# A conditioned residual RNN: a counted threshold for the states, seeds in two parts, and output transposes behind two steps

**Profiler page.** One profiled execution on the slowest core, in us unless ns is written; L12 is line 12 of the kernel. 1 busy time (PEld: TensorE's weight loads), 2 busy tenths in 40 slices (PEclk: granted clock), 3 DMA queues, 4 the chain that ended last, 5 costly groups with the idle time before them and its releaser, 6 DMA issues.

```text
span 369.3 us, 41741 instructions
## 1 busy us (share of the span) xinstructions
PE 354.0 (96%) x19103; PEld 237.9 (64%) x19103; DVE 96.4 (26%) x434; ACT 155.3 (42%) x1027; POOL 2.7 (1%) x12
## 2 busy tenths in 40 slices
PE   6989999999999999999999999999999999999995
PEld 4667666666666666666666666666666666666663
DVE  2302312322331331232232223223223312312321
ACT  2223444444444444444444444444444444444442
POOL 2000000000000000000000000000000000000000
PEclk9999999999999999999999999999999999999998
DMA  3000000000000000000000000000000000000000
GB/s 102 11 4 8 15 14 9 12 14 14 7 14 14 8 13 14 13 8 14 14 7 14 14 8 14 14 12 9 14 14 7 14 14 8 14 14 14 7 7 14
DMA packets 5523, 5.16 MB, mean 14 GB/s; under 512 B 584, under 2 KB 5516, under 8 KB 5516
## 3 DMA queue, kind: packets, MB, share of 16 engines
q1 hardware_dynamic: 4700, 4.27, 4.0%
q10 hardware_dynamic: 816, 0.79, 0.6%
HBM read 2.95 MB, written 2.10 MB: 14 GB/s over the span
## 4 chain that ended last, share of the span: by engine, by line
PE 94%; issue 2%; DMA 1%; DVE 1%; POOLq 0%; ACT 0%; SPq 0%; DVEq 0%
PE z_all L226 59%; PE idle_ps L207 20%; PE lin_ps L226 5%; PE input_ps L226 5%; PE rows_ps L219 3%; PE rows_ps L213 3%; DMA x_rows<-in_x_dram 1%; POOLq L46 0%; ACT h_t L466 0%; DVE out_rows L382 0%; SPq L158 0%; DVE sum_t L369 0%; DVE z_all L378 0%; DVE xs_t L352 0%; DVE lin_t L407 0%
## 5 line engine op out<-in xcount | busy, mean ns | idle before, releaser
L226 PEld LDWEIGHTS z_all<-h_t,wh_sb 128*32 128x32 f32 x16384 | 197.1, 112 | 117.4 <-ACT h_t L466 88.7
L226 PE MATMUL z_all<-h_t,wh_sb 128*32 128x4 f32 x16384 | 241.0, 178 | 7.9 <-issue 2.4
L466 ACT ACTIVATE h_t<-z_all 128x4 f32<-128x4 f32 x1024 | 153.4, 174 | 207.2 <-PE z_all L226 206.7
L207 PE MATMUL idle_ps<-zeros 128*32 128x512 bf16 (+1 forms) x389 | 139.8, 360 | 0.0
L378 DVE TENSOR_TENSOR z_all<-input_ps,bias_t 128x64 f32<-128x64 f32 x66 | 15.2, 232 | 140.6 <-ACT h_t L466 139.4
L207 PEld LDWEIGHTS idle_ps<-zeros 128*32 128x32 bf16 x389 | 39.4, 101 | 0.0
L357 DVE TENSOR_TENSOR lin_t<-lin_ps,demod 128x128 f32<-128x128 f32 x32 | 9.3, 291 | 107.4 <-PE lin_ps L226 107.4
L226 PE MATMUL lin_ps<-xs_t,w_sb 128*32 128x64 f32 x1056 | 28.7, 228 | 0.0
L226 PE MATMUL input_ps<-x_next,wx_sb 128*32 128x64 f32 x1024 | 26.7, 223 | 0.0
L369 DVE TENSOR_TENSOR sum_t<-x_now,h_t 128x32 f32<-128x32 f32 x130 | 21.3, 203 | 5.2 <-issue 5.1
L226 PEld LDWEIGHTS lin_ps<-xs_t,w_sb 128*32 128x32 f32 x1056 | 19.8, 114 | 0.1
(11 more groups left out here) (34 smaller groups left out, 12.6 us busy)
## 6 DMA issues: line engine op xcount, KB each, us to landing
x_rows<-in_x_dram SPq DMA_DIRECT2D x33, 64.0 KB
out_dram<-out_rows SPq DMA_DIRECT2D x32, 64.0 KB
w_sb<-in_L_cond_weight_dram ACTq DMA_DIRECT2D x1, 256.0 KB, 2.9
wx_sb<-in_L_cond_Wx_dram ACTq DMA_DIRECT2D x1, 256.0 KB, 3.1
wh_sb<-in_L_cond_Wh_dram ACTq DMA_DIRECT2D x1, 256.0 KB, 3.0
cond_rows<-in_cond_dram SPq DMA_DIRECT2D x1, 4.0 KB
bias_t<-in_L_cond_b_dram SPq DMA_DIRECT2D x1, 1.0 KB, 3.3
```

What stands on the lines that cost most here:

```text
L207: nc.tensor.matmul(idle_ps[0:Q, 0:n], zeros[:, 0:Q], zeros[:, 0:n], start=True, stop=True, tile_position=(0, 0))
L226: last = nc.tensor.matmul(dst[Q * q:Q * (q + 1), :], weights[:, at:at + Q], moving, tile_position=(0, Q * q), **flags)
L466: nc.scalar.activation(h_t[:, half, B * s:B * (s + 1)], z_columns(s % 2, half, at, at + B), ACT.Tanh).then_inc(h_ready[half], 1)
```

**Timings so far.**

| what | value |
|---|---|
| time, median of 3 runs (lowest, highest) | 371.53 us (370.78, 372.49) |
| the profiled execution: time, span | 371.14 us, 369.3 us |
| TensorE matmuls, busy | 354.0 us, 96% of the span |
| ScalarE, busy | 155.3 us, 42% |
| VectorE, busy | 96.4 us, 26% |
| mean granted TensorE clock | 0.997 |
| one tanh activation, mean | 174 ns, x1024 |
| one seed write, mean | 232 ns, x66 |
| chain that ended last | PE 94%, issue 2%, the rest 4% |

**Task.**

```python
# x: (4, 512, 256), cond: (4, 256), the three weights: 256 x 256, all float32
def _L0_cond_ref(Efou, y, weight):
    ys = y * (1.0 / np.sqrt(256))
    d = jax.lax.rsqrt(jnp.einsum('bi,io->bo', ys * ys, weight * weight) + 1e-08)
    return jnp.einsum('bsi,io->bso', Efou * ys[:, None, :], weight) * d[:, None, :]

def _L1_cond_ref(x, h0, Wx, Wh, b):
    xp = jnp.einsum('ntd,dh->nth', x, Wx) + b
    def step(prev_h, xp_t):
        next_h = jnp.tanh(xp_t + prev_h @ Wh)
        return (next_h, next_h)
    _, hs = jax.lax.scan(step, h0, jnp.swapaxes(xp, 0, 1))
    return jnp.swapaxes(hs, 0, 1)

x = x + _L0_cond_ref(x, cond, weight)
out = x + _L1_cond_ref(x, cond, Wx, Wh, b)
```

**Modification.** The wait for the states compares with a register that is counted up by one after each step, where before each wait had `turn + s`. The seeds of a parity are written in two parts: slots 0 to 6 of the next block when steps 12 (even) and 13 (odd) are done, slot 7 when steps 0 and 1 of the next block are done. TensorE waits for them after the products of steps 13 and 14, and 1 and 2, in front of 256 columns of zeros (512 before). The wait for the odd seeds in step 1 is now behind the products of step 0. The output transposes of the two halves stand behind steps 7 and 8, where before both stood behind step 7. Ahead of the loop the energy products come before the transposes of x, and on VectorE the energies before x.

```diff
+SEED_FILL = 256
-OUT_TRANSPOSE = 7
+OUT_TRANSPOSE = (7, 8)
+LATE = 2
...
+    EARLY = SLOTS - LATE // 2
...
-            pe.wait_ge(x_first_loaded, DMA)
-            transpose_x(1)
             pe.wait_ge(ys_sq_ready, 1)
             pe.wait_ge(w0_sq_ready, HALVES)
...
             last.then_inc(energy_summed, 1)
+            pe.wait_ge(x_first_loaded, DMA)
+            transpose_x(1)
...
+            h_due = pe.alloc_register("h_due")
+            pe.reg_mov(h_due, 1)
...
-                        pe.wait_ge(h_ready[k], turn + s if s else turn)
+                        pe.wait_ge(h_ready[k], h_due)
...
+                pe.reg_add(h_due, h_due, 1)
+
+            pe.wait_ge(z_seeded[0], 1)
...
-                    if s < 2:
-                        pe.wait_ge(z_seeded[s], turn)
-                    recurrence(turn, s)
+                    recurrence(s)
                     if s == X_TRANSPOSE:
+                        pe.wait_ge(z_seeded[1], turn)
                         pe.wait_ge(x_loaded, turn + (DMA - 1))
...
+                    elif s in (1, 2):
+                        pe.wait_ge(z_last_seeded[(s - 1) % 2], turn + (L - 1))
+                        stream_zeros(SEED_FILL)
...
-                    elif s == OUT_TRANSPOSE:
-                        pe.wait_ge(sum_ready, turn + (HL - 1))
-                        stream_zeros(HALVES * N)
-                        transpose_out()
+                    elif s in OUT_TRANSPOSE:
+                        half = OUT_TRANSPOSE.index(s)
+                        if half == 0:
+                            pe.wait_ge(sum_ready, turn + (HL - 1))
+                            stream_zeros(N)
+                        last = transpose_out(half)
+                        if half == HALVES - 1:
+                            last.then_inc(out_transposed, 1)
+                    elif s in (L - 3, L - 2):
+                        pe.wait_ge(z_seeded[(s - 1) % 2], turn + L)
+                        stream_zeros(SEED_FILL)
...
-            take_x(1)
             dve.wait_ge(energy_summed, 1)
...
+            take_x(1)
...
             with turns(dve, 0, 1) as i:
+                for parity in range(2):
+                    states_written(i * L + parity + 2)
+                    seed(parity, EARLY, SLOTS).then_inc(z_last_seeded[parity], L)
                 dve.wait_ge(x2_kept, 2 * i + 1)
                 add_out(HL, L)
...
-                states_written(i * L + L)
-                seed(0, L)
-                states_written(i * L + L + 1)
-                seed(1, L)
+                for parity in range(2):
+                    states_written(i * L + L - 2 + parity)
+                    seed(parity, 0, EARLY).then_inc(z_seeded[parity], L)
```

More of the change, by code:

```diff
@@ L41, in build_cond_residual_rnn @@
     assert HALVES == 2 and D == HALVES * P and T == BLOCKS * L and BLOCKS >= 4 and N <= P
-    assert X_TRANSPOSE < LOAD_AT < LINEAR[0] and LINEAR[-1] < OUT_TRANSPOSE < HL < INPUT[0] and INPUT[-1] < L - 2
-    assert OUT_TRANSPOSE < STORE_AT
+    EARLY = SLOTS - LATE // 2
+    assert X_TRANSPOSE < LOAD_AT < LINEAR[0] and LINEAR[-1] < OUT_TRANSPOSE[0] and INPUT[-1] < L - 3
+    assert OUT_TRANSPOSE[-1] <= HL < INPUT[0] and OUT_TRANSPOSE[-1] < STORE_AT
     ctx = ExitStack()
@@ L123, in build_cond_residual_rnn @@
         z_seeded = [sem("z_even_seeded"), sem("z_odd_seeded")]
+        z_last_seeded = [sem("z_even_last_seeded"), sem("z_odd_last_seeded")]
         x_loaded = sem("x_loaded")
@@ L215, in transpose_x, with transpose_out @@
                 last.then_inc(x_transposed, 1)
[L217 to L221, removed]
+            def transpose_out(half):
+                return nc.tensor.transpose(out_ps[:, half * P:(half + 1) * P],
+                                           sum_t[:, half].rearrange("p b t -> p (b t)"), ident[:])
             def by_tiles(dst, weights, half, moving, **flags):
@@ L285, in _, with recurrence @@
             ORDERS = ([(0, 0), (0, 1), (1, 0), (1, 1)], [(0, 0), (1, 0), (0, 1), (1, 1)])
-            def recurrence(turn, s):
+            h_due = pe.alloc_register("h_due")
+            pe.reg_mov(h_due, 1)
+            def recurrence(s):
                 before = B * ((s - 1) % L)
@@ L336, in _ @@
             pe.wait_ge(sum_ready, HL * (2 * BLOCKS + 1))
-            transpose_out()
+            for half in range(HALVES):
+                last = transpose_out(half)
+            last.then_inc(out_transposed, 1)
         @block_ctx.vector
@@ L370, in add_out, with seed @@
                 last.then_inc(sum_ready, HL)
-            def seed(parity, count):
-                src = input_ps[:, 0:HALVES * N].rearrange("p (h b u v) -> p v h u b", h=HALVES, b=B, v=2)[:, parity]
+            def seed(parity, lo, hi):
+                src = input_ps[:, 0:HALVES * N].rearrange("p (h b u v) -> p v h u b", h=HALVES, b=B, v=2)
                 banks = z_all[:, parity * HALVES * BANK:(parity + 1) * HALVES * BANK]
@@ L376, in seed @@
                     .rearrange("p h (u b) -> p h u b", b=B)
-                every = bias_t[:].rearrange("p (h u b) -> p h u b", u=1, b=1).broadcast_to([P, HALVES, SLOTS, B])
-                nc.vector.tensor_tensor(dst, src, every, ALU.add).then_inc(z_seeded[parity], count)
+                every = bias_t[:].rearrange("p (h u b) -> p h u b", u=1, b=1)\
+                    .broadcast_to([P, HALVES, hi - lo, B])
+                return nc.vector.tensor_tensor(dst[:, :, lo:hi], src[:, parity, :, lo:hi], every, ALU.add)
             def copy_out(n):
@@ L412, in _ @@
             for parity in range(2):
-                seed(parity, 1)
+                seed(parity, 0, EARLY).then_inc(z_seeded[parity], 1)
             dve.wait_ge(lin_first_ready, HALVES)
@@ L438, in _ @@
                 dve.wait_ge(input_summed, i + 2)
-                states_written(i * L + L)
-                seed(0, L)
-                states_written(i * L + L + 1)
-                seed(1, L)
+                for parity in range(2):
+                    states_written(i * L + L - 2 + parity)
+                    seed(parity, 0, EARLY).then_inc(z_seeded[parity], L)
+            states_written(BLOCKS * L + 1)
             add_out(HL, L)
```

**Outcome.** New time over old: 1.162, so slower.

The changed kernel took 431.87 us (median of four executions, 429.76 to 432.57) against 371.17 us: a ratio of 1.162, 95% interval 1.157 to 1.167. Where a ratio stands beside a spread further down, it compares undisturbed executions, and the spread shows them all.

What follows compares the result with a forecast made beforehand. Each step was taken as a closed ring of weights and products, two half activations and the next products. Gains of 3.8 + 1.3 + 0.5 = 5.6 us, some given back, made 366.7 us, range 363.5 to 370.0.

Steps and rivals of the forecast that it cites:

- zeros in a step's gap: In each step's 0.2 us gap: nearly everything else hides there; shorter zeros were weighed only by whether they fit.
- The named way to slower: Steps 13 and 14: seed's write and shorter zeros do not fit, 6.4 us, giving 374 us; slower overall had chance 0.10.
- Output transposes: Steps 7 and 8: one transpose moves into the next step's gap, saving 0.12 us in 32 blocks, 3.8 us.
- The counted register: Wait ahead of each step's weight load: 0.05 us leave no room for an addition, so moving it gains 0.
- Seeds in two parts: Loop's end: loses the wait for the seeds and their late write, 0.04 of 0.09 us a block, 1.3 us.
- Energies ahead of x: At the start: VectorE's 1.92 us wait for the demodulation largely goes, but products of x hold TensorE; 0.5 us.

**Why the prediction was wrong.**

**The main cause was not in the sum at all: TensorE's clock.** The forecast was 366.7 us, some 5 us less than before (a sum of gains of 5.6 us, of which a little was given back); the time was 431.87. The step that failed is the one that treated zeros in a step's gap as filler that costs and gives nothing, so that halving them in steps 1, 2, 13 and 14, around the loop's end, was only a question of whether they still fit. In this kernel they hold the clock. The kernel before, with nothing changed but 256 instead of 512 columns of zeros in those four steps, took 438.56 us, and its recorded granted clock fell from 0.997 to 0.605. The changed kernel with 512 columns put back there took 373.16 us in the median, at 0.968 in the profiled execution. At the low level (1.2 GHz) a block takes 13.40 us, at the high one (2.4 GHz) 10.77 us, and the changed kernel spent 79% of its span at the low one. The 512 columns are not all of it: with them put back, four of ten executions still took 385 to 408 us. The split of the output transposes, which takes out another 576 columns in steps 7 and 8, is the suspect, but that stays open.

The Trainium skill, "TensorE: Matmul & The Clock Gate", section "Part 1: The HAM clock gate", says that the slow clock is the default and that activity of the engine releases it. By that rule, filler is not free to remove, and the runs agree: less filler at an unchanged order of work gave 0.605 instead of 0.997. The same page of the Trainium skill, section "A second HAM failure mode: psum-queue depth-cycling", tells of a clock that moves up and down because the engine idles briefly and often between groups of matmuls. The up and down is in this trace, too; the idling can't be read from it, since matmuls show as busy in 97% of the span (96% before, at a steady clock).

**The named way to slower was not the one that came.** It said that seeds and zeros would not fit into steps 13 and 14 and push the next steps by 0.1 us each, to 374 us. The zeros there do start about 0.2 us late, but at full clock the next steps start 0.63 and 0.70 us later, as before.

**Output transposes: right for a block, not shown for the time.** The forecast was 0.12 us a block from moving one of the two transposes from step 7 to step 8. Those two steps together went from 1.45 to 1.33 us, and with the split alone blocks took 10.71 instead of 10.84 us in an execution of 367.07 us. But the split also takes out 576 columns of zeros, and three other executions of that kernel took 372.56, 378.43 and 381.37 us, against 372.97 us for the kernel before.

**The counted register: wrong, counted as 0.** The reading was that 0.05 us from an activation's end to the next weight load leave no room for an addition. That holds inside a block, whose steps kept 0.63 and 0.70 us with the register, but was carried over to the loop's end, where no such row had been read. With the register alone the kernel took 376.08 us against 372.97, blocks of 11.00 us instead of 10.84, and the extra 0.17 us lies between step 15 and step 1. In 32 blocks 0.16 us are 5.1 us; the medians differ by 3.1 us, and the interval of the ratio (1.006 to 1.016) holds both. Why a counter added after each step costs time just there, where the loop's branch follows, was not tried.

**Seeds in two parts: right in direction, too small.** 1.3 us were counted, 0.04 us a block. With the register and the split transposes in both, and 512 columns of zeros in both, blocks at full clock took 10.90 us with whole seeds and 10.83 us with the seeds in two parts: 0.07 us, or 2.2 us in 32 blocks. With 256 columns the one block wholly at full clock took 10.77 us, another 0.06 us less, which belongs to the shorter zeros. All of it was hidden behind the register's cost at the same place, so the pair across the loop's end, from step 15 to step 1, grew from 1.42 to 1.49 us.

**Energies ahead of x: right.** 0.5 us were counted; the first step's products came 0.39 us earlier (9.61 instead of 10.00 us), because VectorE then waited for the linear product instead of the demodulation. The profiled executions of the three kernels with the new order start that step at 9.50 to 9.68 us, those of the four with the old order at 9.91 to 10.38 us.

At full clock the terms add up: -0.12 (transposes) + 0.16 (register) - 0.07 (seeds) - 0.06 (shorter zeros) = -0.09 us a block, and measured were 10.77 - 10.84 = -0.07. With a clock that held, that would have been an estimated gain of 2 to 3 us, not 5.6.

**What to carry to other kernels.**

Before shortening matmuls that only fill a gap, look at the granted clock and ask what in the kernel keeps it up; then change the filler alone and look again, because the price (60 us here) has nothing to do with how long the filler takes: here less of it made the kernel slower. A counter that replaced the sum in each wait left ordinary steps as they were and cost 0.16 us at the loop's end: look there as well as at an ordinary step. If a change thins the filler, judge it by several executions and by the length of a block at each level of the clock, since a block that is shorter at full clock says nothing about the time.

**What the runs showed of the hardware that was not expected.**

A shorter filler in four of 16 steps does not show in the busy share of the page, which reads 97%, but it was the difference between a clock that held from block to block and one that fell 14 times and rose again 13 times. After the first block, 12 of the 13 falls came in steps 0 to 2 of a block, while the steps with the shorter zeros (13, 14, 1 and 2) were running or had just run. The other, at 234 us, came in step 5; those four steps and the two between them had been on TensorE from 228.3 to 232.4 us (same columns as the stages above):

```profile
233.00:233.50 0.50, 0.50 (x34) 1.00 0.00 0
233.50:234.00 0.50, 0.50 (x26) 0.93 0.19 61
234.00:234.50 0.50, 0.50 (x40) 0.50 0.18 61
```

A view can show a granted clock for which the trace has no entry. In the kernel before, the stage from 8 to 16 us reads 1.00, yet 512 columns of zeros took 0.59 us there and 0.38 us later. The stage, and TensorE's timeline early and in mid-run:

```profile
8.00:16.00 8.00, 7.53 (x293) 1.00 0.03 10
```

```profile
11.49 0.59 PE L207 MATMUL idle_ps<-zeros 128*32 128x512 bf16 x1
...
181.25 0.38 PE L207 MATMUL idle_ps<-zeros 128*32 128x512 bf16 x1
```

The changed kernel shows which level each length belongs to; its clock reads 0.50 at 139 us and 1.00 at 216 us:

```profile
139.38 0.59 PE L214 MATMUL idle_ps<-zeros 128*32 128x512 bf16 x1
...
216.46 0.38 PE L214 MATMUL idle_ps<-zeros 128*32 128x512 bf16 x1
```

So the kernel before started at the lower level. The trace's list of clock levels has its first entry at 32.4 us in that kernel (8.65 us in the changed one), and up to there the view and the mean count full clock; with those 32.4 us at 0.5 its mean would be about 0.95 instead of 0.997. Behind the first entry, list and lengths agree in all seven traces, but for single matmuls at a change of level. One execution of the changed kernel with 512 columns behind the seed waits took 399.21 us and lists a mean of 0.998. A clock that rose late would give both, but its trace was not kept, so that is not shown; a mean near 1 alone does not show that the clock was high throughout.
